# A gate and layernorm kernel: x loaded in two layouts, with the scaling, the gate banks and the ends of the steps rearranged

**Profiler page.** How to read it: one execution, slowest core, us unless ns; L and a number is a source line. 1 busy time by engine, 2 the same in 40 slices (tenths; PEclk the granted TensorE clock), 3 DMA queues, 4 the chain that set the end, 5 groups by cost and what they waited for, 6 DMA issues and landing times.

```text
span 70.6 us, 1543 instructions
## 1 busy us (share of the span) xinstructions
PE 63.6 (90%) x459; PEld 57.3 (81%) x459; DVE 49.8 (71%) x206; ACT 50.5 (72%) x175; POOL 38.6 (55%) x78
## 2 busy tenths in 40 slices
PE   4997999999998999999999999999999999947900
PEld 4986869996976999999999999999999978835600
DVE  0065286599979389969968996996898798692420
ACT  0805151978995999899899989989998937912330
POOL 7300000069969938965992996598399554037000
PEclk9999999999999999999999999999999999999997
DMA  0978992000029334078054416807002400723125
GB/s 2 284 163 322 369 413 114 2 9 0 0 67 378 153 109 193 21 286 269 28 241 160 193 53 244 274 28 283 23 0 97 200 9 0 297 114 130 63 103 194
DMA packets 3891, 10.39 MB, mean 147 GB/s; under 512 B 549, under 2 KB 1066, under 8 KB 3882
## 3 DMA queue, kind: packets, MB, share of 16 engines
q1 hardware_dynamic: 3592, 10.01, 38.6%
q10 hardware_dynamic: 290, 0.28, 1.2%
HBM read 6.09 MB, written 4.20 MB: 146 GB/s over the span
## 4 chain that ended last, share of the span: by engine, by line
PE 76%; DVE 7%; ACT 6%; issue 3%; POOL 3%; POOLq 0%; DVEq 0%
PE bank L800 34%; PE bank L823 8%; PE bank L730 8%; PE bank L850 5%; PE bank L807 5%; PE bank L689 4%; PE bank L701 2%; DVE xg_gain L564 2%; PE bank L842 2%; DVE junk_v L551 2%; PE bank L714 2%; DVE wg_lo L569 2%; PE bank L857 2%; POOL rs L319 1%; ACT bank L395 1%
## 5 line engine op out<-in xcount | busy, mean ns | idle before, releaser
L306 POOL TENSOR_TENSOR xg<-x_sb,xg_gain 128x1024 f32<-128x1024 f32 x8 | 19.1, 2395 | 12.2 <-DVE xg_gain L564 12.2
L800 PE MATMUL bank<-wg_x,xT 128*128 128x266 f32 x72 | 21.8, 394 | 0.5 <-DVE z L551 0.4
L551 DVE CUSTOM_DVE_ANT_0 junk_v<-bank,wg_sb 128x256 f32<-128x256 f32 x32 | 13.3, 419 | 5.3 <-ACT bank L395 5.2
L401 ACT ACTIVATE junk_a<-bank,stat 128x256 f32<-128x256 f32 x32 | 14.9, 469 | 0.8 <-PE bank L823 0.8
L800 PE MATMUL bank<-wg_hi,xT_hi 128*128 128x266 f32 x28 | 13.5, 482 | 0.0
L584 DVE SCALAR_TENSOR_TENSOR xg<-xg,pt,bank 128x256 f32<-128x256 f32 x30 | 13.0, 475 | 0.6 <-PE bank L850 0.6
L800 PEld LDWEIGHTS bank<-wg_x,xT 128*128 128x128 f32 x72 | 11.3, 191 | 1.8 <-DVE z L551 1.1
L395 ACT ACTIVATE bank<-bank 128x256 f32<-128x256 f32 x32 | 12.2, 382 | 0.0
L319 POOL TENSOR_TENSOR rs<-ve,minus_half 128x4 f32<-128x4 f32 x8 | 8.3, 1037 | 6.3 <-DVE ve L622 6.3
L376 ACT ACTIVATE xT<-bank,gain 128x512 f32<-128x512 f32 x15 | 10.3, 685 | 1.5 <-PE bank L730 1.5
L394 ACT ACTIVATE stat<-bank 128x9 f32<-128x9 f32 x32 | 5.6, 176 | 6.1 <-PE bank L807 6.0
(11 more groups left out here) (101 smaller groups left out, 104.4 us busy)
## 6 DMA issues: line engine op xcount, KB each, us to landing
x_sb<-in_x SPq DMA_DIRECT2D x8, 512.0 KB, 3.7
out<-xg SPq DMA_DIRECT2D x6, 512.0 KB, 2.6
out<-xg SPq DMA_DIRECT2D x3, 256.0 KB, 2.0
xg_gain<-late_gain_rows SPq DMA_DIRECT2D x1, 512.0 KB, 4.2
wv_sb<-in_wv SPq DMA_DIRECT2D x1, 256.0 KB, 2.9
wo_sb<-in_wo SPq DMA_DIRECT2D x1, 256.0 KB, 3.1
wg_a<-in_wga SPq DMA_DIRECT2D x1, 256.0 KB, 5.6
wg_x<-in_wgx SPq DMA_DIRECT2D x1, 256.0 KB, 5.9
```

Source lines behind the costliest of these rows:

```text
L306: pool.tensor_tensor(xg[:, b], x_sb[:, x_slot(b, u)], xg_gain[:, b:b + 1].to_broadcast([P, TILES, D]), ALU.mult).then_inc(xg_ready, 1)
L401: nc.scalar.activation(junk_a[:, u, i], e_pair(b, u, i // 2)[:, (i % 2) * D:(i % 2 + 1) * D], ACT.Square, bias=stat[:, u, i, BATCH:BATCH + ...
L551: nc.vector.tensor_tensor_reduce(junk_v[:, i], h_bank[i % 2][:, 0:D], wg2_sb[:], 1.0, 0.0, ALU.mult, ALU.add, accum_out=z[:, u, i:i + 1]). ...
L800: mm(h_bank[i % 2][:, 0:GATE_COLS], x1, w, start=(n == 0), stop=False)
```

**Timings so far.**

| what | value |
|---|---|
| median of two runs | 74.02 us |
| the profiled execution's own time | 72.38 us |
| its span in the trace | 70.6 us |
| TensorE, busy share | 90% |
| ScalarE, busy share | 72% |
| VectorE, busy share | 71% |
| GpSimd, busy share | 55% |
| chain of waits, share of TensorE | 76% |
| moved by DMA | 10.39 MB, mean 147 GB/s |
| mean granted clock of TensorE | 0.994 |

**Computes.**

```python
mask = (cond < 0.8)                      # (8, 256); a row with no 1 gets one at its index
x    = x + mask[:, None, :] * x          # so x is scaled per feature by 1 or 2
a    = (cond @ Wv.T + bv) @ Wo.T + bo    # (8, 256), one row per block
h    = gelu(concat([x, a]) @ Wg1.T + bg1)
g    = sigmoid(h @ Wg2.T + bg2)          # one number per token
f    = g * a + (1 - g) * x
out  = x + (f - mean(f)) * rsqrt(var(f) + 1e-5) * gamma + beta
```

**Modification.** The host hands over x a second time with features on partitions (`xt`), and the kernel loads each block in both layouts, into three slots each. The turning of x on TensorE goes. ScalarE makes the high part straight from the loaded block and, a tile later, the scaled first half of the features (`whole_k0`); VectorE makes the second half (`whole_k1`) and the low part behind the combines; for block 0 ScalarE makes both halves. The gate uses three PSUM banks in place of two, its side columns are split to both sides of the weights, and a step multiplies only a range that covers those it needs. `bg1` comes in as 16 rows that ScalarE copies into the bank. TensorE gets matmuls on ones at two places of the start. For the last block tanh precedes the last square, variance precedes the combines, the factor rows are written by one product ahead of `pt`, and the two scaled tiles are shared out to VectorE and ScalarE. `mean` is no longer copied but read out of `stat`.

```diff
+XG_PIECES = 2
 HALF = BATCH // 2
...
-MEAN = D + BATCH
...
-L_ROWS = Q_ROWS + TILES * MU_PARTS
+SIDE = 3
+W_AT = SIDE + 1
+W_END = W_AT + D
+GATE_COLS = W_END + 1 + BATCH - SIDE
+PARTS, BETA_PARTS = 3, 2
+Q_ROWS = BATCH * TILES * PARTS
+MU_ROWS = Q_ROWS + TILES * PARTS
...
 
-WARM_UP, WARM_UP_SQUARES, WARM_UP_POWER = 26, 14, 20
...
-        turn, h_bank, e_bank = bank[0:2], bank[2:4], bank[4:8]
-        lhs_bank = turn[1][:, 0:P]
+        spare, e_bank = bank[0], bank[4:8]
+        h_bank = [bank[2], bank[3], spare]
+        lhs_bank = bank[1][:, 0:P]
...
+
+        def h_at(n):
+
+            return n % len(h_bank) if n < (BATCH - 1) * TILES else (n + 1) % 2
+
+        def h_last(n):
+
+            return max((m for m in range(n) if h_at(m) == h_at(n)), default=-1)
...
+        def gate_cols(b):
+
+            return slice(b - b % 2, W_END) if b < SIDE else slice(W_AT, W_END + 2 + (b - SIDE + 1) // 2 * 2)
+
+        def stat_cols(b):
+
+            return slice(b, SIDE + 1) if b < SIDE else slice(0, b - SIDE + 2)
+
+        def cov_at(b):
+
+            return b if b < SIDE else b - SIDE + 1
+
+        def mean_at(b):
+
+            return SIDE if b < SIDE else 0
...
             sp.dma_start(consts_sb[:], consts).then_inc(s_consts, 16)
+            sp.dma_start(xt_sb[:, 0], xt_v[0]).then_inc(xt_loaded[0], 16)
+            sp.dma_start(wg_a[:].rearrange("p k e -> p (k e)"), wga).then_inc(s_wga, 16)
+            sp.dma_start(wg_x[:, :, W_AT:W_END], wgx.rearrange("p (k e) -> p k e", k=KB)).then_inc(s_wgx, 16)
+            sp.dma_start(wg2_sb[:], wg2.to_broadcast([P, D])).then_inc(s_wg2, 16)
+            sp.dma_start(xt_sb[:, 1], xt_v[1]).then_inc(xt_loaded[1], 16)
             sp.dma_start(x_sb[:, 0], x_v[0]).then_inc(x_loaded[0], 16)
-            sp.dma_start(wg_a[:].rearrange("p k e -> p (k e)"), wga).then_inc(s_wga, 16)
-            sp.dma_start(wg_x[:, :, 0:D], wgx.rearrange("p (k e) -> p k e", k=KB)).then_inc(s_wgx, 16)
-            sp.dma_start(wg2_sb[:], wg2.to_broadcast([P, D])).then_inc(s_wg2, 16)
...
+            sp.wait_ge(xt_loaded[0], 16)
             sp.dma_start(x_sb[:, 1], x_v[1]).then_inc(x_loaded[1], 16)
-
-
-            sp.wait_ge(x_loaded[0], 16)
-            sp.dma_start(x_sb[:, SLOTS], x_v[SLOTS]).then_inc(x_loaded[0], 16)
 
             sp.wait_ge(gain_rows_ready, 1)
             sp.dma_start(rows_dram, gain_rows[HALF:BATCH]).then_inc(gain_rows_stored, 16)
+            sp.dma_start(xt_sb[:, 2], xt_v[2]).then_inc(xt_loaded[2], 16)
+            sp.dma_start(x_sb[:, 2], x_v[2]).then_inc(x_loaded[2], 16)
...
-                if later(s, 1) and has(s, -2):
-
-                    sp.wait_ge(xT_psum, (s + 1) * KB)
-                    sp.wait_ge(xg_ready, s + 1)
-                    sp.dma_start(x_sb[:, u], x_v[s + 2]).then_inc(x_loaded[u], 16)
+                nxt = s + 2
+                if X_SLOTS <= nxt < BATCH:
+
+                    sp.wait_ge(xT_ready, s)
+                    sp.wait_ge(k1_ready, max(s - 1, 0))
+                    sp.wait_ge(xT_hi_ready, max(s - 1, 0))
+                    sp.wait_ge(xT_lo_ready, max(s - 1, 0))
+                    sp.dma_start(xt_sb[:, x_slot(nxt)], xt_v[nxt]).then_inc(xt_loaded[x_slot(nxt)], 16)
+                    sp.wait_ge(xg_ready, s * XG_PIECES)
+                    sp.dma_start(x_sb[:, x_slot(nxt)], x_v[nxt]).then_inc(x_loaded[x_slot(nxt)], 16)
...
-            def scaled_x(b, u, turn_of):
-
-                pool.wait_ge(x_loaded[u], turn_of)
-                pool.tensor_tensor(xg[:, b], x_sb[:, x_slot(b, u)],
-                                   xg_gain[:, b:b + 1].to_broadcast([P, TILES, D]), ALU.mult).then_inc(xg_ready, 1)
+                pool.memset(lhs[:, u, MU_ROWS:L_ROWS], 1.0).then_inc(cleared, 1)
+
+            def scaled_x(b):
+
+                pool.wait_ge(x_loaded[x_slot(b)], nth_load(b))
+                step_of = TILES // XG_PIECES
+                for i in range(0, TILES, step_of):
+                    at = slice(i, i + step_of)
+                    pool.tensor_tensor(xg[:, b, at], x_sb[:, x_slot(b), at],
+                                       xg_gain[:, b:b + 1].to_broadcast([P, step_of, D]), ALU.mult).then_inc(xg_ready, 1)
...
+                if b == LAST:
+                    pool.wait_ge(pool_step, base + 2)
+                    pool.tensor_tensor(tq[:, 1], tm[:], stat[:, u, :, mean_at(b)], ALU.mult).then_inc(pool_step, 1)
...
+                if b == LAST:
+                    at = slice(LAST * TILES * PARTS, MU_ROWS)
+                    pool.tensor_tensor(
+                        lhs[:, SLOTS, at].rearrange("p (w i c) -> p w i c", w=2, i=TILES), tq[:].unsqueeze(3).to_broadcast([P, 2, TILES, PARTS]),
+                        rs[:].unsqueeze(1).unsqueeze(3).to_broadcast([P, 2, TILES, PARTS]), ALU.mult).then_inc(lhs_ready, 2)
+                    pool.tensor_tensor(pt[:, u], tm[:], rs[:], ALU.mult).then_inc(pt_ready, 1)
+                    return
...
-            def evacuate(b, k, to):
-
-                act.wait_ge(xT_psum, b * KB + k + 1)
-                nc.scalar.activation(to, turn[k][:], ACT.Copy, scale=gain[:, k, b:b + 1]).then_inc(xT_ready, 1)
...
+            def scaled(b, k, to):
+
+                return nc.scalar.activation(to, xt_sb[:, x_slot(b), k], ACT.Copy, scale=gain[:, k, b:b + 1])
+
+            def whole_k0(b, o):
+
+                act.wait_ge(xt_loaded[x_slot(b)], nth_load(b))
+                if b >= SLOTS:
+                    act.wait_ge(e_ready, (b - 1) * PAIR)
+                scaled(b, 0, xT[:, o, 0]).then_inc(xT_ready, 1)
+
+            def high_k0(b, o):
+
+                act.wait_ge(xt_loaded[x_slot(b)], nth_load(b))
+                scaled(b, 0, xT_hi[:, o]).then_inc(xT_hi_ready, 1)
...
             act.wait_ge(table_loaded, 1)
+            act.wait_ge(s_bg1, 2 * 16)
+            act.wait_ge(bias_bank_open, 1)
+            nc.scalar.activation(h_bank[1][:, 0:D], bg1_lanes[:], ACT.Copy).then_inc(bg1_ready, 1)
...
-            evacuate(0, 0, xT[:, 0, 0])
+            whole_k0(0, 0)
+            scaled(0, 1, xT[:, 0, 1]).then_inc(first_k1_ready, 1)
...
+                        act.wait_ge(lhs_ready, (s - 1) * 2)
+
+                    kept = slice(s, W_AT) if s < SIDE else slice(W_END, W_END + s - SIDE + 2)
+                    nc.scalar.activation(stat[:, u, i, stat_cols(s)], h_bank[h_at(s * TILES + i)][:, kept], ACT.Copy).then_inc(stat_ready, 1)
+                    nc.scalar.activation(h_bank[h_at(s * TILES + i)][:, W_AT:W_END], h_bank[h_at(s * TILES + i)][:, W_AT:W_END], ACT.Gelu).then_inc(gelu_done, 1)
...
                     if first:
                         act.wait_ge(row_parts_ready, 1)
                         nc.scalar.activation(gain_rows[:], e_bank[3][:, 0:D], ACT.Copy).then_inc(gain_rows_ready, 1)
-                    evacuate(s + 1, 0, xT[:, o, 0])
-                    act.wait_ge(xT_ready, (s + 1) * KB)
-                    nc.scalar.activation(xT_hi[:, o], xT[:, o, 0], ACT.Copy).then_inc(xT_hi_ready, 1)
+                    high_k0(s + 1, o)
                     tile(1)
-                    evacuate(s + 1, 1, xT[:, o, 1])
+                    whole_k0(s + 1, o)
                     tile(2)
...
                 elif s == LAST + 1:
                     square(2, LAST, o)
+                    tanh()
                     square(3, LAST, o)
-                    tanh()
                 else:
-                    scaled_last(PAIR)
                     rows_high(LAST)
                     scaled_last(PAIR + 1)
...
-            nc.vector.tensor_scalar(wg_x[:, :, COV:COV + BATCH], a_cent[:], -2.0, None, ALU.mult).then_inc(cov_ready, 1)
+            nc.vector.tensor_scalar(wg_x[:, :, 0:SIDE], a_cent[:, :, 0:SIDE], -2.0, None, ALU.mult).then_inc(cov_ready, 1)
+            nc.vector.tensor_scalar(wg_x[:, :, W_END + 1:GATE_COLS], a_cent[:, :, SIDE:BATCH], -2.0, None, ALU.mult).then_inc(cov_ready, 1)
...
                 def low_part():
 
                     b = s + 1
                     dve.wait_ge(xT_hi_ready, b)
-                    nc.vector.scalar_tensor_tensor(xT_lo[:, o], turn[0][:], gain[:, 0, b:b + 1], xT_hi[:, o].bitcast(f32),
+                    nc.vector.scalar_tensor_tensor(xT_lo[:, o], xt_sb[:, x_slot(b), 0], gain[:, 0, b:b + 1], xT_hi[:, o].bitcast(f32),
                                                    ALU.mult, ALU.subtract).then_inc(xT_lo_ready, 1)
+
+                def whole_k1():
+
+                    b = s + 1
+                    dve.wait_ge(xt_loaded[x_slot(b)], nth_load(b))
+                    if b >= SLOTS:
+                        dve.wait_ge(e_ready, (b - 1) * PAIR)
+                    nc.vector.tensor_scalar(xT[:, o, 1], xt_sb[:, x_slot(b), 1], gain[:, 1, b:b + 1], None, ALU.mult).then_inc(k1_ready, 1)
...
-                    nc.vector.tensor_copy(mean[:, o], stat[:, o, :, BATCH]).then_inc(dve_step, 1)
...
                         variance()
                     logit(0)
                     if first:
+                        low_weights()
```

(162 more changed lines are left out.)

79 lines of the change are left out of this document (38 added, 41 removed).

**Effect.** The kernel now needs 8.0% more time.

The changed kernel takes 78.64 us (median of 11 runs, 78.01 to 80.66) where the kernel before takes 72.84 us (10 runs beside it). The ratio is 1.080, with an interval of 1.074 to 1.087: slower by 8%. The profiled execution has a span of 76.3 us where it was 70.6.

The account below looks back on a forecast made before the run. VectorE was to bound steady steps of 5.5 to 5.6 us; five steps saving 2.8 us, plus 0.87, about 1.0 and about 0.7, gave 5.4 us off the profiled 72.4: 67.0 us, between 65.0 and 69.5.

Parts of the forecast that it names:

- the price of VectorE's work: Steady step: VectorE gains the second-half scaling, loses the mean copy, needs about 5.45 us and becomes the slowest engine.
- the upper bound for the new scaling: VectorE, steady step: scaling half a block from SBUF costs at most the low part's 0.74 us, over as many elements.
- the forecast's own estimate of 0.5: VectorE, steady step: the added scaling of half a block from SBUF was put at 0.5 us.
- The turn of block 0: Start, ahead of the first gate: this turn lay on the chain of waits; removing it saves 0.87 us.
- From there to the gate of block 2: Steps 0 and 1: the high part's pass no longer waiting for the whole one, and a third gate bank, bring about 1.0.
- The rearranged end: End: tanh ahead of the last square, variance ahead of the combines, one product writing the factor rows; about 0.7 us.
- The feared way: Transfers, 1.57 MB a step: at no more than 220 GB/s, steps of 7.1 us, about 76 us; slower by over 2%: 0.03.
- the 283 that the forecast had asked for: Steady step: steps of 5.55 us need transfers at 283 GB/s, below the 337 of the full share.

**Why the prediction was wrong.**

**The main cause.** Two VectorE instructions of a step, the low part and the scaling of the second half, read their data from SBUF alone in the change. Each is held while a GpSimd instruction of the product x times gain is under way: the low part takes 1.75 us at the median where it runs in 0.75 unhindered, the scaling 1.37 for 0.48. That is 1.89 us a step on the engine that ends the step last, and the step grew from 6.10 to 7.46 us. With GpSimd's product cut to one column a tile, x loaded straight to where the product goes, and every other instruction kept, the step is 5.57 us (1.89 under 7.46) and the kernel took 66.79 us; the change takes 78.64, and the kernel before 72.8. Over the seven blocks the two waits add up to 9.6 of the 11.9 us between those runs, and two waits of a 4-column VectorE instruction (`cb`) to 1.4; the rest was not taken apart.

**Where the forecast failed.** The step that failed was the price of VectorE's work, put at about 5.45 us a step where it was 7.09. The forecast left the low part at the 0.74 us of the kernel before, though its first operand was to move from PSUM to SBUF, and took that 0.74 as the upper bound for the new scaling, from the number of elements alone. It added VectorE up as if it were alone. In the kernel before, every large VectorE instruction of a step had at least one tensor operand in PSUM, and those do not feel GpSimd: the combine takes 0.475 us before and after, the low part 740 to 746 ns in seven blocks, though GpSimd's product was under way:

```profile
L558 DVE SCALAR_TENSOR_TENSOR xT_lo<-bank,gain,xT_hi x7: 740/742/746, 14.8 to 53.4; 128x512 fp32r<-128x512 f32 x7
```

```profile
40.73 2.37 POOL L306 TENSOR_TENSOR xg<-x_sb,xg_gain 128x1024 f32<-128x1024 f32 x1
...
41.18 0.75 DVE L558 SCALAR_TENSOR_TENSOR xT_lo<-bank,gain,xT_hi 128x512 fp32r<-128x512 f32 x1
```

So 0.74 us was no bound for an instruction whose data is all in SBUF. Unhindered, the new scaling takes 0.48 us, as the forecast's own estimate of 0.5 had it; what was left out is the wait.

**The row that showed it.** The old trace had one large instruction of this kind, the low weights, a difference of two SBUF tensors of 266 columns. It ran while GpSimd's first products did (14.65 to 19.54 us):

```profile
L569 DVE TENSOR_TENSOR wg_lo<-wg_x,wg_hi x1: 1193/1193/1193, 16.1 to 16.1; 128x266 fp32r<-128x266 f32 x1
```

That is longer than the 0.74 us of 512 columns from PSUM. A 4-column instruction behind it, `cb`, took 0.85 us in the same stretch and 0.17 elsewhere. The change makes the low weights ahead of the product, and there they take 433 ns:

```profile
L637 DVE TENSOR_TENSOR wg_lo<-wg_x,wg_hi x1: 433/433/433, 12.3 to 12.3; 128x266 fp32r<-128x266 f32 x1
```

**Held, not slowed.** With the product in one piece the scaling started 0.20 us after it and ended 0.29 us after its end; with four pieces its median is 0.82 us, with two 1.37, with one 2.45. The kernel took 73.61, 78.64 and 81.47 us, in that order. The Trainium skill, in "SBUF — State Buffer", section "Who interferes with whom", says that VectorE and GpSimd share a pair of SBUF ports, taken as an exclusive lock for a whole instruction, and that VectorE instructions contend for it if they have two SBUF inputs while GpSimd reads SBUF, or run in a 2-port mode such as `tensor_scalar` can enter. By that rule the forecast would have had to add a wait of up to one piece for each of the two, and the traces agree with it: the low part and the scaling take 1.0 and 0.9 us beyond their free durations, with pieces of about 1.3 us.

**Not the rest of the change.** In the kernel before, the low part alone made from SBUF took the time to 81.54 us, with x still turned by TensorE. Nor is it that GpSimd is busy and its results come late: with the scaling moved to ScalarE, and GpSimd's work as it was, the changed kernel took 71.21 us. With the product held back until the low part was made it took 74.66 us, as the wait passed to VectorE's variance instructions of 4 columns (`cc` 1.12 us for 0.16).

**What was right, and what was luck.** Without the product the kernel took 66.79 us, and the forecast was 67.0. The step was forecast at 5.5 to 5.6 us and was 5.57 there, but not for the reason given: VectorE was to be the slowest engine at 5.45 us, with TensorE at about 5.15. The trace has VectorE at 5.20 and TensorE at 5.54; TensorE still set the step, and its four bracket matmuls took 0.74 us for 0.47, as their weight load waited for VectorE's factors. Two terms missed the other way round. The turn of block 0 was priced at 0.87 us; the first gate started 0.70 us earlier in the changed kernel and 0.33 (9.83 for 10.16) in the run without the product. From there to the gate of block 2 the forecast took 1.0 us off, and that run gave about 2.2, a part of it at the start, where the old kernel's low weights had waited (1.19 us for 0.43). The rearranged end was priced at 0.7 us; 9.66 us lay between the end of the last gate and the end of the span (55.34 to 65.0), against 10.21 before (60.39 to 70.6), so it gave 0.55. So the sum came out near 67 partly by luck.

**The feared way.** The forecast gave slower by over 2% a chance of 0.03, and put it down to the transfers. They were not it: in the run without the product, with as many bytes to move, they moved 282 GB/s in a steady step of 5.57 us, close to the 283 that the forecast had asked for.

**What to carry to other kernels.**

When an operand moves from PSUM to SBUF, or a VectorE instruction comes to have all its data in SBUF, look at what GpSimd does in the same stretch: add a wait of up to one GpSimd instruction to each, and search the old trace for an instruction of that kind that overlaps GpSimd. The kinds held here had two tensors in SBUF, or were the scaling, with one tensor and a factor per partition. If the work must stay there, keep one operand in PSUM, give it to ScalarE (71.21 us here), or cut GpSimd's instruction into shorter pieces (73.61 us), which shortens each wait but does not remove it. Of these only the move to ScalarE made the kernel faster than before (0.972 of it). Moving GpSimd's instruction in time helps in full only if the place it moves to holds no VectorE instruction of the same kind, however small.

**What the runs showed of the hardware that was not expected.**

- The wait is inside the recorded duration of VectorE's instruction. The idle time before it is 0.0, and no row of VectorE's waits names GpSimd; a busy VectorE (78% of the span here) was in part a waiting one. A wide spread between the shortest and the median duration of one form (479 and 1365 ns) was the sign here.
- Size is no protection. An instruction of 4 columns was held for 1.0 us (`cc`, 1.18 for 0.16).
- An instruction with one SBUF tensor and a factor per partition was held like those with two (the scaling, up to 2.54 us for 0.48), while one with a tensor in PSUM and one in SBUF was not (the combine at 0.475 us, the old low part at 0.743).
- It goes both ways. In the changed kernel the low part of one step began at 21.61 us, and GpSimd's factor product of 96 columns, which began at 21.73, took 0.84 us where another step has 0.35:

```profile
21.73 0.84 POOL L387 TENSOR_TENSOR lhs<-qt,consts_sb 128x96 f32<-128x96 f32 x1
...
34.94 0.35 POOL L387 TENSOR_TENSOR lhs<-qt,consts_sb 128x96 f32<-128x96 f32 x1
```

- GpSimd's own time grew as the product was cut: 2384 ns in one piece, 1374 each in two, 848 each in four. Where the scaling and the low part did not run in its gaps, the whole product took 2.36 us in one piece, 2.51 in two and 2.80 in four, about 0.15 for each further piece; where they did, it took 2.68 in two pieces and 3.43 in four.
